# Filler matmuls, set-up copies and bias terms of the attention stage moved in an eight-block model kernel

### What is the reference?

```python
x = x + attn_a(layernorm(x))        # the stage that the change acts in
x = x + ffn(layernorm(x))           # fp4 weights, overlapped with it
x = x + forget(layernorm(x))        # q, k, v and f have biases
...

# attn_a
k_eff = (W_dq.T @ W_uq.T @ W_uk).reshape(nh, hs, kvl)
v_eff = (W_uv.T @ W_o.T).reshape(kvl, nh, hs).transpose(1, 0, 2)
c_kv  = x @ W_dkv.T
q     = x @ W_dq.T @ W_uq.T
attn  = softmax(causal(einsum(q, k_eff) @ c_kv / sqrt(hs)))
y     = einsum(attn @ c_kv, v_eff)

# forget
q = shape(hidden_states @ Wq.T + bq)     # k, v and f alike
out = out.reshape(S, B, H) @ Wo.T + bo
```

### Which lines change?

The fillers ahead of the first projections go from two to five, those before batch 0's transposes from four to one with two more behind them; the ten-record group before the first scores gives way to five bf16 ones in bank 3. Batch 0's score pairs get 6, 3, 2, 1, 1, 1 fillers behind them, batch 1's first two pairs one each, and the units from 8 on in batch 1 one ahead of each. VectorE takes batch 0's statistics before the copy of `mT`, norms it earlier, and takes over the copy of batch 0's queries from ScalarE; batch 0's keys are projected into bank 5. GpSimd forms one of the three bias terms in each of batches 0, 1 and 2.

```diff
--- before.py
+++ after.py
@@ -27,7 +27,7 @@
 TWO_PI_LO = 2 * np.pi - TWO_PI_HI
-N_DVE_ATTN, N_DVE_QUANT, N_DVE_ALL = 8, 8 + 10, 8 + 10 + 3 + 6
+N_DVE_ATTN, N_DVE_QUANT, N_DVE_ALL = 9, 9 + 10, 9 + 10 + 3 + 6
 N_POOL_THETA, N_POOL_TABLES = 10, 10 + 7
 TERMS = 3
 N_POOL_ALL = N_POOL_TABLES + 3 + 18 + (3 + NB) + 2 + 2 + 11
@@ -163,7 +163,8 @@
 FIRST_SLOTS = 2
-FIRST_V_BANK = 7
+FIRST_K_BANK, FIRST_V_BANK, FILL_BANK = 5, 7, 3
+FIRST_FILL = (6, 3, 2, 1)
 def links_by(step):
@@ -551,17 +552,17 @@
                         table(pool.tensor_tensor(rope[:, l, t], ropeC[:, t], rows[:, l], ALU.mult))
                     table(pool.tensor_scalar(w1s[:, l], f_at[f"w1_{l}"], f_at[f"ln_g{l}"], None, ALU.mult))
-            def bias_terms():
+            def bias_term(k):
                 acc = ff[0:TERMS].rearrange("p n c -> p (n c)")[:, 0:CQ + C]
-                for k in range(TERMS):
-                    table(pool.tensor_copy(terms[:], biases[:]))
-                    if k < TERMS - 1:
-                        table(pool.tensor_tensor(biases[:], biases[:], terms[:], ALU.subtract))
-                    table(pool.tensor_scalar(part[:] if k else acc, terms[:], ident[0:TERMS, k:k + 1], None, ALU.mult))
-                    if k:
-                        table(pool.tensor_tensor(acc, acc, part[:], ALU.add))
-                table(pool.tensor_copy(terms[:], acc))
+                table(pool.tensor_copy(terms[:], biases[:]))
+                if k < TERMS - 1:
+                    table(pool.tensor_tensor(biases[:], biases[:], terms[:], ALU.subtract))
+                table(pool.tensor_scalar(part[:] if k else acc, terms[:], ident[0:TERMS, k:k + 1], None, ALU.mult))
+                if k:
+                    table(pool.tensor_tensor(acc, acc, part[:], ALU.add))
+                if k == TERMS - 1:
+                    table(pool.tensor_copy(terms[:], acc))
             def tap_tables():
@@ -688,7 +689,8 @@
                             tap_tables()
                             late_fill()
                             local_tables()
-                            bias_terms()
+                        if i < TERMS:
+                            bias_term(i)
                     continue
                 def weigh_values(v, s):
@@ -1286,24 +1288,26 @@
                     hidden_dve(L)
+            dve.wait_ge(first_loaded, 16)
+            first_stats(0)
             dve.wait_ge(setup_pe, 1)
             dve.tensor_copy(mT[:], bank[0][:, 0:C]).then_inc(setup_dve, 1)
-            dve.wait_ge(first_loaded, 16)
-            first_stats(0)
             dve.wait_ge(setup_pe, 2)
             dve.tensor_scalar(qproj[:], bank[2][:, 0:C], float(AHD) ** -0.5, None, ALU.mult).then_inc(setup_dve, 1)
+            first_apply(0)
             dve.wait_ge(setup_pe, 3)
             dve.tensor_copy(ve[:], bank[3][0:KVL, 0:C]).then_inc(setup_dve, 1)
             dve.wait_ge(setup_pe, 4)
             dve.tensor_copy(keffT[:], bank[1][0:KVL, 0:C]).then_inc(setup_dve, 1)
-            first_apply(0)
+            dve.wait_ge(setup_pe, 5)
+            dve.tensor_copy(vproj[:], bank[4][:, 0:C]).then_inc(setup_dve, 1)
             dve.wait_ge(setup_pe, 6)
             dve.tensor_copy(kproj[:], bank[2][:, C:2 * C]).then_inc(setup_dve, 1)
-            dve.wait_ge(setup_pe, 5)
-            dve.tensor_copy(vproj[:], bank[4][:, 0:C]).then_inc(setup_dve, 1)
             dve.wait_ge(wa_loaded, 16 * len(attn_loads))
             dve.tensor_copy(identb[:], ident[:]).then_inc(setup_dve, 1)
             dve.tensor_copy(maskb[:], a_at["causal"].rearrange("p (o k) -> p o k", o=1).broadcast_to([P, 4, P])).then_inc(setup_dve, 1)
+            dve.wait_ge(sems["misc_ready"], vals[1].at("misc_ready", 0, 1))
+            dve.tensor_copy(qT[:, 0], bank[6][:, 0:T]).then_inc(setup_dve, 1)
             dve.wait_ge(x_loaded, 16)
             for i in range(1, FIRST_SLOTS):
                 first_stats(i)
@@ -1422,9 +1426,9 @@
                 act.wait_ge(sems["misc_ready"], v.at("misc_ready", i, 1))
                 act.activation(qT[:, i % 2], bank[6][:, 0:T], ACT.Copy)
-            def take_keys(v, i, m):
-
-                ins = act.activation(kM[:, i % 2, m], bank[6][:, T:2 * T], ACT.Identity, scale=heads_of[:, m:m + 1])
+            def take_keys(v, i, m, b=6):
+
+                ins = act.activation(kM[:, i % 2, m], bank[b][:, T:2 * T], ACT.Identity, scale=heads_of[:, m:m + 1])
                 if m == 3:
                     ins.then_inc(sems["misc_used"], 1)
@@ -1456,9 +1460,9 @@
                 vp = vals[2]
                 take_xT(v, 0, bank[6])
                 act.wait_ge(wa_loaded, 16 * len(attn_loads))
-                take_queries(v, 0)
+                act.wait_ge(sems["misc_ready"], v.at("misc_ready", 0, 1))
                 for m in range(4):
-                    take_keys(v, 0, m)
+                    take_keys(v, 0, m, FIRST_K_BANK)
                 act.wait_ge(setup_pool, N_POOL_FILL)
                 take_values(v, 0, FIRST_V_BANK)
                 for g in range(A_UNITS * NB + S_GATE + 1):
@@ -1730,7 +1734,7 @@
             def setup_attn():
                 pe.wait_ge(setup_pool, 3)
-                keep_clock_fp32(hq[:].rearrange("p t c -> p (t c)")[:, 0:T], 2)
+                keep_clock_fp32(hq[:].rearrange("p t c -> p (t c)")[:, 0:T], 5)
                 pe.wait_ge(own_loaded, 16)
                 pe.matmul(bank[0][:, 0:C], wuqT[:], wdqO[:], start=True, stop=True).then_inc(setup_pe, 1)
                 pe.matmul(bank[2][:, 0:C], wdq[:], wuqO[:], start=True, stop=True).then_inc(setup_pe, 1)
@@ -1745,8 +1749,9 @@
                 pe.wait_ge(setup_dve, 4)
                 pe.matmul(bank[2][:, C:2 * C], wdkv[:], keffT[:], start=True, stop=True).then_inc(setup_pe, 1)
-                keep_clock_fp32(ident[:], 4)
+                keep_clock_fp32(ident[:], 1)
                 transpose_x(vals[1], 0, bank[6])
+                keep_clock_fp32(ident[:], 2)
             def setup_transposes(groups):
@@ -1780,6 +1785,9 @@
                 products = []
                 for u in (s, s + 1):
                     t, heads, keys = attn_unit(u, 4)
+                    if i == 1 and s >= S_SETUP_REST:
+
+                        keep_clock(SCORE_BANKS[u % 3], 1)
                     b, rows_ = bank[SCORE_BANKS[u % 3]], slice(KVL * (u % 4), KVL * (u % 4) + KVL)
                     own = slice(t * P, (t + 1) * P)
                     split = lambda a: a.rearrange("p (h k) -> p h k", k=keys)[:, :, own]
@@ -2183,10 +2191,10 @@
                 pe.transpose(dst[:, 0:P], XH[:, i, 0], ident[:])
                 pe.transpose(dst[:, P:T], XH[:, i, 1], ident[:]).then_inc(sems["xT_psum"], 1)
-            def project_queries_keys(v, i):
+            def project_queries_keys(v, i, b=6):
                 pe.wait_ge(sems["xT_ready"], v.at("xT_ready", i, 1))
                 pe.matmul(bank[6][:, 0:T], qproj[:], xT[:], start=True, stop=True)
-                pe.matmul(bank[6][:, T:2 * T], kproj[:], xT[:], start=True, stop=True).then_inc(sems["misc_ready"], 1)
+                pe.matmul(bank[b][:, T:2 * T], kproj[:], xT[:], start=True, stop=True).then_inc(sems["misc_ready"], 1)
             def project_values(v, i, b=6):
                 if i:
@@ -2201,10 +2209,11 @@
                 setup_attn()
                 pe.wait_ge(setup_dve, 6)
-                project_queries_keys(v, 0)
+                project_queries_keys(v, 0, FIRST_K_BANK)
                 project_values(v, 0, FIRST_V_BANK)
-                keep_clock_fp32(ident[:], 5)
-
+
+                pe.wait_ge(setup_dve, 8)
+                keep_clock(FILL_BANK, 5)
                 pe.wait_ge(setup_dve, N_DVE_ATTN)
                 for g in range(A_UNITS * NB + S_TURN + 1):
                     i, s = divmod(g, A_UNITS)
@@ -2214,6 +2223,10 @@
                         pe.wait_ge(sems["misc_used"], v.at("misc_used", i, 2))
                     if i < NB and s % 2 == 0:
                         attn_scores(v, i, s)
+                        if i == 0:
+                            keep_clock(FILL_BANK, FIRST_FILL[min(s // 2, 3)])
+                        if i == 1 and s < S_SETUP_GATES:
+                            keep_clock(FILL_BANK, 1)
                     if 2 <= g < A_UNITS * NB + 2:
                         attn_transpose(v, *divmod(g - 2, A_UNITS))
                     if s == S_TOKENS and h is not None:
```

### What does the profiler show before the change?

One profiled execution on the slowest core, in us unless ns is written; L12 is line 12 of the kernel. 1 busy time (PEld: TensorE's weight loads), 2 busy tenths in 40 slices (PEclk: granted clock), 3 DMA queues, 4 the chain that ended last, 5 costly groups with the idle time before them and its releaser, 6 DMA issues.

```text
span 642.5 us, 11532 instructions; the slowest of 8 cores (633.9 to 642.5 us)
## 1 busy us (share of the span) xinstructions
PE 562.3 (88%) x4235; PEld 380.5 (59%) x4235; DVE 450.4 (70%) x1185; ACT 364.8 (57%) x953; POOL 224.8 (35%) x303
## 2 busy tenths in 40 slices
PE   7898998999989899787887887778898999989987
PEld 6565766666666666354565665453574667846556
DVE  3359377869696785699999997875838445675573
ACT  3467486777767764266666554133656555146564
POOL 5596123334234232345565574001304000041130
PEclk9689699999999996979889798799999999999999
DMA  8920000000000000000000000000000000000000
GB/s 210 271 87 1 1 2 2 2 1 1 2 1 2 2 2 1 0 2 1 1 0 2 1 1 2 0 1 0 2 1 2 1 1 1 2 1 2 1 1 9
DMA packets 4102, 9.93 MB, mean 15 GB/s; under 512 B 866, under 2 KB 3374, under 8 KB 3790
## 3 DMA queue, kind: packets, MB, share of 16 engines
q1 hardware_dynamic: 3998, 9.11, 4.9%
q10 hardware_dynamic: 48, 0.08, 0.2%
HBM read 9.06 MB, written 0.13 MB: 14 GB/s over the span
## 4 chain that ended last, share of the span: by engine, by line
PE 47%; DVE 31%; ACT 10%; issue 8%; POOL 3%; DMA 1%; POOLq 0%; ACTq 0%; DVEq 0%
PE bank L1794 7%; PE bank L1804 7%; ACT arena_prob L1451 4%; PE bank L1837 3%; PE bank L1821 3%; PE bank L1786 2%; POOL inv L614 2%; DVE amax L865 2%; DVE arena_history L1048 2%; DVE dots L1049 2%; DVE arena_setup L879 2%; PE bank L2092 1%; DVE arena_setup L1016 1%; DVE arena_setup L1015 1%; DVE arena_setup L980 1%
## 5 line engine op out<-in xcount | busy, mean ns | idle before, releaser
L786 DVE TENSOR_REDUCE nmax<-bank 128x2 f32<-128x512 f32 (+1 forms) x96 | 61.7, 684 | 63.3 <-PE bank L1794 63.3
L1451 ACT ACTIVATE arena_prob<-bank,nmax 128x128 f32<-128x128 f32 (+1 forms) x256 | 91.2, 439 | 11.4 <-DVE nmax L786 11.3
L1442 ACT ACTIVATE arena_prob<-bank 128x512 f32<-128x512 f32 x96 | 58.5, 610 | 63.7 <-PE bank L1804 63.6
L1837 PE MATMUL bank<-maskb,identb 128*128 128x512 bf16 x266 | 72.6, 393 | 0.3 <-DVE arena_history L802 0.3
L1804 PE MATMUL bank<-fixed,arena_prob 128*128 128x128 f32 x384 | 67.8, 303 | 3.6 <-ACT arena_prob L1442 3.6
L1804 PEld LDWEIGHTS bank<-fixed,arena_prob 128*128 128x128 f32 x384 | 43.8, 150 | 29.1 <-issue 24.6
L1794 PE MATMUL bank<-arena_setup 32*128 32x256 f32 (+1 forms) x512 | 59.2, 362 | 0.0
L1794 PEld LDWEIGHTS bank<-arena_setup 32*128 32x128 f32 x512 | 40.0, 197 | 17.0 <-issue 15.0
L599 POOL TENSOR_TENSOR lrstd<-lvar,mhalf 128x1 f32<-128x1 f32 x12 | 6.7, 560 | 114.0 <-DVE lvar L1104 114.0
L614 POOL TENSOR_TENSOR inv<-ssq,mhalf 128x8 f32<-128x8 f32 x16 | 26.6, 1677 | 40.6 <-DVE ssq L1130 40.6
L1837 PEld LDWEIGHTS bank<-maskb,identb 128*128 128x128 bf16 x266 | 25.7, 102 | 23.8 <-issue 7.2
(11 more groups left out here) (317 smaller groups left out, 1338.6 us busy)
## 6 DMA issues: line engine op xcount, KB each, us to landing
packF<-in_packF SPq DMA_DIRECT2D x1, 3122.0 KB
packG<-in_packG SPq DMA_DIRECT2D x1, 2560.0 KB, 12.0
X<-in_x_tiled SPq DMA_DIRECT2D x1, 896.0 KB, 9.5
arena_history<-in_const_rope SPq DMA_DIRECT2D x1, 256.0 KB
arena_history<-in_rows SPq DMA_DIRECT2D x1, 256.0 KB
arena_history<-in_const_masks_f SPq DMA_DIRECT2D x1, 192.0 KB
maskG<-in_const_mask_g SPq DMA_DIRECT2D x1, 192.0 KB
wC<-in_cw SPq DMA_DIRECT2D x3, 64.0 KB
```

Of the source, the lines that this page charges most:

```text
L786: dve.tensor_reduce(out_[:, u, 0:heads], bank[SCORE_BANKS[u % 3]][:, 0:heads * keys].rearrange("p (h k) -> p h k", k=keys), AX.X, ALU.max, ...
L1442: act.activation(probT[:, u % 4], bank[WEIGHT_BANK][:], ACT.Copy).then_inc(sems["pt_copied"], 1)
L1451: ins = act.activation(prob[:, u % 2, m * keys:(m + 1) * keys], bank[SCORE_BANKS[u % 3]][:, m * keys:(m + 1) * keys], ACT.Exp, bias=nmax[: ...
L1837: pe.matmul(bank[b][:], identb[:], maskb[:].rearrange("p h k -> p (h k)"), start=True, stop=True)
```

### What were the times without the change?

| what | value |
|---|---|
| time, median of 3 runs | 647.31 us (645.3 to 656.65) |
| profiled execution, its own time | 644.34 us |
| its span, slowest core (7) | 642.5 us |
| PE busy | 562.3 us (88%) |
| DVE busy | 450.4 us (70%) |
| ACT busy | 364.8 us (57%) |
| POOL busy | 224.8 us (35%) |
| the chain that ended last | PE 47%, DVE 31%, ACT 10%, issue 8%, POOL 3% |

### Faster or slower?

The edit saved 1.2% of the run time.

| | before | after |
|---|---|---|
| time, median of 20 runs each | 652.13 us (643.09 to 657.15) | 646.76 us (636.62 to 655.85) |
| ratio, 95% interval | | 0.9883 (0.985 to 0.9916) |
| profiled execution's own time | 644.34 us | 647.77 us |
| its span, slowest core | 642.5 us (core 7) | 646.0 us (core 2) |
| PE, DVE, ACT, POOL busy | 562.3, 450.4, 364.8, 224.8 us | 577.0, 449.7, 364.5, 226.3 us |

The account below looks back on a forecast made before the run. The prediction took TensorE, at a low granted clock, to bound the attention stage. From 647.3 us it took 8.6 for the clock and added 1 for the opening and 0.8 for other fillers: 640.5 us, range 634.5 to 647.5 us.

Parts of the forecast that it names:

- The low clock of the opening costs 8.6 us, and fillers give it back: TensorE, attention opening: bf16 matmuls in idle places bring every core near core 0, 633.9 against 642.5 us: minus 8.6 us.
- It also takes two thirds of the bias terms out of GpSimd's queue: GpSimd's queue: bias terms hold the next reciprocal root until 53.95 us, around TensorE's second idle place; no size of its own.
- The opening costs 1 us more: Opening: five fillers end near 7.8 us, first projections 2.9 us later, partly given back: about plus 1 us.
- The rest of the fillers add under 1 us: Remaining fillers, some 0.2 us each, add under 1 us where they miss idle time; 0.8 us in the sum.
- One core of eight still loses its clock in batch 0 or 1: Strongest contrary case: the slowest core carries the low stretch and the later opening, 649 us; no separate chance given.

### Why was the prediction right in its sum and wrong in four of its steps?

The forecast was 640.5 us from a median of 647.3, a ratio of 0.9895, made of a gain of 8.6 us from TensorE's clock, a loss of 1 us in the opening and 0.8 us of filler. Measured: a ratio of 0.9883 (0.985 to 0.9916), and 646.76 us, inside the range; the kernel before took 652.13 us in the runs beside it. That the sum came out is in part luck: the largest gain was put down to one cause that two share, two costs were mis-sized in opposite directions, and the bias terms, on which the gain turned, had no term at all.

The main cause of the gain is that the bias terms left GpSimd's queue ahead of batch 2's tokens, at the time when TensorE began to come for these tokens earlier. With the bias terms alone put back in batch 0, everything else kept, the gain was gone: 0.9991 (0.996 to 1.0023) of the time before, against 0.9883, and the first up-projection of batch 2 started at 85.4 and not 81.55 us on the median core and at 90.2 and not 82.0 us on the slowest. With the fillers between the scores of batches 0 and 1 alone the kernel took 0.9994 (0.996 to 1.0028), and with these and the spread bias terms 0.9897 (0.9855 to 0.9939). TensorE's waits show why. It waited for batch 2's tokens on three of eight cores before the change, on four with the fillers alone, on seven with the whole change but the bias terms together, by up to 6.4 us, and on no core of the five kernels whose bias terms were spread.

The second cause is TensorE's clock. In batch 0 it fell to 1.2 GHz behind the first scores on seven of eight cores, and the fillers hold it. Their share is seen in the timelines and not in the whole time: the changed kernel without them took 0.9891 (0.9784 to 0.9999), too wide an interval to tell from 0.9883, and its first up-projection of batch 2 started at 83.7 and not 81.55 us on the median core (one profile each; before the change it was 88.05). The spread bias terms alone took 0.9963 (0.9899 to 1.0027). The two single gains add to 0.4% and together they give 1.0%; this difference alone is within the intervals, so that the parts need each other is shown by the waits and by the two runs with the bias terms together, and not by that sum.

- **"The low clock of the opening costs 8.6 us, and fillers give it back."** The clock part is right: all eight cores hold 1.00 from 16 to 40 us after the change, one of eight did before, and without the batch fillers six ran 24 to 32 us at 0.50 again. The price, the difference of two cores of one execution (633.9 against 642.5 us), came out near the measured 7.6 us. But it isn't the fillers' price. Alone they start batch 1 about 3.3 us earlier, and the whole time stays (0.9994): where TensorE came early it waited for GpSimd, 4.5 us on the slowest core of that run, and its low clock in batch 1 lasted as long as before, 10.2 us on the median core. And the fast core differed in more than batch 0: from 44 us on it was at the low clock for 6.8 us and the slow one for 10.2.
- **"It also takes two thirds of the bias terms out of GpSimd's queue."** Named, rightly placed in the queue, and not priced: this is the step that failed. It was taken for a help to the clock ahead of its second fall. It is that too (from 44 to 96 us 10.2 us at the low clock before, 6.8 us after, medians), but it is a limit of its own. The slack at the hand-over of batch 2's tokens should have been read on every core: the core with the slow clock had them 3.9 us before TensorE came, and three others had none and waited up to 2.7 us, the core with the fast clock among them (1.2 us).
- **"The opening costs 1 us more."** Too much for two of the eight cores (0.1 us), wrong in its sign for six. Five fillers took 4.6 us on every core, not 5.2. That isn't the clock: the matmuls start 0.43 us apart in both kernels, and the 2.08 us of two fillers, which the sum divided by two, holds the last one's own end as well. The folding products then started 2.3 us later. What the change took out or moved behind them made that up (the parts were not told apart): the two cores whose projections still ran at the slow rate (1.06 us for the values' in the timeline) had their first scores at 16.5 us, against 16.4 us before (median). On the other six the projections ran at near twice the rate (0.61 us), and the first scores came about 2.2 us earlier. (The Trainium skill, TensorE: Matmul & The Clock Gate, Part 1, names two rates, 1.2 and 2.4 GHz, and says that the number of slow matmuls at a start varies from run to run of one kernel. The two rates are seen here; the spread seen here, 13.9 to 16.5 us, is one across the cores of one execution.)
- **"The rest of the fillers add under 1 us."** Too small. Five cores of three kernels, all with spread bias terms, held a clock of 1.00 from 16 to 96 us. From the first scores to the first up-projection of batch 2 the two without batch fillers took 61.8 us, the three with them 64.5 to 64.6 us. The fillers cost 2.8 us where the clock would have held anyway, so they aren't all off the path. What they repay is larger: over the same stretch the cores without them that were at the low clock for 17 us up to 44 us and for 6.8 us behind it took 70.3 to 71.0 us, and those with them, with nothing up to 44 us and the same 6.8 us behind it, 66.8 to 67.3 us.
- **What the opening is worth at the end is open.** With its fp32 fillers put back as they were, all else kept, the ratio was 0.9914 (0.9856 to 0.9972), and fillers and bias terms without any of the opening's changes gave 0.9897: neither differs from 0.9883 beyond the intervals. The timelines don't agree either. The first of these starts the up-projection at 83.6 us on the median core, 2.0 us behind the whole change; the second, with the same late first scores (16.0 against 14.3 us), at 81.64, level with it. The cores of that second profile were at the low clock for 3.4 us from 44 us on, and for 6.8 us in the two others (medians), and one profile each can't tell whether this belongs to the kernel. The new VectorE order was not run by itself.
- **"One core of eight still loses its clock in batch 0 or 1."** In batch 0 none of the eight did in the profiled execution. In batch 1 all eight did, as before the change, but for a shorter time: core 7 sat near 0.50 from 68 to 78 us before and from 62 to 68 us after. The forecast's 649 us for this case did not come about; the stretch was in the kernel before as well.

### What carries over to other kernels?

When a stall is removed from one engine, read how much slack the next hand-over has, and read it on every core: here one core had 3.9 us and three had none, and a 3.3 us earlier start gained nothing in the whole time. Test such parts in a square (neither, each, both), since each part's own run (0.9994 and 0.9963, both within noise of 1) would have had both dropped. A mark early in the timeline, read on every core, shows what the whole time, which scatters by more than ten microseconds, hides; but it is one execution, and with the bias terms alone spread its cores started that first up-projection of batch 2 between 77.8 and 87.1 us. To price a filler, compare cores that held their clock with and without it.

### What did the runs show of the hardware?

A few matmuls more at the very start can bring the faster rate earlier: with five fp32 fillers ahead of the first products instead of two, six of eight cores (four of eight in the profile without the batch fillers) ran the projections behind them at near twice the rate (0.61 against 1.06 us), and with these fillers put back none had its first scores before 15.9 us (13.9 to 14.4 on the six). The granted clock doesn't show this: it reads 1.00 from 0 to 18 us on core 7 in both kernels, and only the durations tell the two rates apart.

An idle TensorE isn't the only thing seen ahead of a fall. Before the change the fall on core 7 follows a stretch with 0.26 us of PE work in two (core 7 before; columns: stretch, its length, busy time of PE, PEld, DVE, ACT and POOL, granted clock, DMA share, GB/s):

```profile
18.00:20.00 2.00, 0.26 (x6) 0.07 (x2) 1.29 (x2) 0.98 (x4) 1.45 (x8) 1.00 0.86 287
20.00:22.00 2.00, 1.77 (x10) 0.94 (x11) 0.00 (x0) 1.21 (x5) 1.37 (x9) 0.55 0.89 266
```

but the fall of batch 1 after the change comes with PE shown busy throughout (core 7 after, the same columns):

```profile
60.00:62.00 2.00, 2.00 (x31) 1.79 (x31) 0.00 (x0) 0.55 (x2) 1.84 (x4) 1.00 0.00 0
62.00:64.00 2.00, 2.00 (x11) 1.00 (x10) 0.00 (x0) 1.69 (x4) 1.82 (x4) 0.55 0.00 0
```

Just ahead of it lie 24 records of fp32 matmuls with one column each, a product of `w1` and `ln_b`:

```profile
58.62 2.46 PE L1776 MATMUL bank<-packF 128*114 128x1 f32 x24
```

All eight cores of the changed kernel fell 2.2 to 3.6 us after the start of this group. That doesn't make it the cause. The same work went by without a fall on six cores of three other kernels, all with spread bias terms: one with these alone, two of the changed kernel without its batch fillers, three with batch fillers and spread bias terms. The first is the fastest of all profiled cores and ends at 628.0 us (its busy time and clock, then its up-projection at 77.76 us):

```profile
64.00:72.00 8.00, 7.69 (x93) 5.46 (x92) 4.84 (x19) 6.36 (x18) 4.82 (x5) 1.00 0.00 1
```

```profile
77.76 1.35 PE L2115 MATMUL bank<-wguT,xqT 128*128 128x352 f32 x4
```

That core had its first scores at 15.96 us, so it took 61.8 us from there. With the batch fillers in place the three cores that kept their clock took 64.5 to 64.6 us; the first of them to reach the up-projection:

```profile
80.62 1.35 PE L2119 MATMUL bank<-wguT,xqT 128*128 128x352 f32 x4
```

Counted from the first scores of the changed kernel, at 14.3 us on the median core, these 64.5 us would end near 78.8 us, 2.7 us ahead of its 81.55 us: an estimate from those three cores of what a clock kept through batch 1 as well would be worth. Why the fall comes there was not tried.
